# Graph layer and mixture of experts: expert weights fetched during the last row tile, row numbers copied one split later, doubled weight chunks spaced apart

### What is the reference?

```python
# x: (4096, 256), adj: (4096, 4096); layernorm over 256
mask = adj > 0
head = mask / max(sqrt(sum(mask * mask, -1)), 1e-12)
inc  = adj + head
x = x + (inc @ layernorm(x)) / sum(inc, -1)

y = layernorm(x)
p = softmax(y @ router_w.T)                 # 8 experts
w, idx = top_k(p, 2); w = w / (sum(w) + 1e-9)
h   = relu(y @ w1[e].T + b1[e])             # 256 -> 1024
out = h @ w2[e].T + b2[e]                   # 1024 -> 256
x = x + sum over the two chosen experts of w * out
```

### Which lines change?

Three things. The weights of experts 2, 4 and 3 are fetched within the last row tile, each as soon as the buffers that it overwrites are free, and those of 6, 5 and 7 behind the loop; before, all six were fetched behind the loop, in order. VectorE's copies of the row numbers for expert tiles 6 and 7 go behind the outputs of tile 2 and the split of tile 4. The row tiles that take two weight chunks are tiles 5, 9, 13 and 17, where they were 5, 7, 9 and 10; the last wait for the weights in TensorE's program gives each of the two semaphores its own full count.

```diff
         def chunks_of(t):
-            first = ([], [], [0], [1], [2], [3, 4], [5], [6, 7], [8], [9, 10], [11, 12])
-            return first[t] if t < len(first) else [t + 2] if t < NT - 2 else []
+            if t < 2:
+                return []
+            twice = min((t + 2) // 4, 5) - 1
+            c = t - 2 + twice
+            return [c, c + 1] if t % 4 == 1 and t < 18 else [c] if c < E * NCH else []
...
+                if t == NT - 1:
+                    for b in range(2):
+                        sp.wait_ge(w_in[b], W_LOADED * (b + 1))
+                    sp.wait_ge(low_ready, 2 * (NT - 1))
+                    load_expert(HE)
+                    sp.wait_ge(acc_done, NT - 2)
+                    load_expert(HE + 2)
+                    sp.wait_ge(low_ready, 2 * NT)
+                    load_expert(HE + 1)
                 if t % 2 and t >= 3:
                     p = (t - 3) // 2
                     store_rows(p)
...
-            for b in range(2):
-                sp.wait_ge(w_in[b], W_LOADED * (b + 1))
-            sp.wait_ge(low_ready, 2 * NT)
-            load_expert(HE)
-            load_expert(HE + 1)
+            sp.wait_ge(low_done, NT)
+            sp.wait_ge(u_ready, 2 * NT)
+            load_expert(6)
             sp.wait_ge(acc_done, NT)
-            sp.wait_ge(u_ready, 2 * NT)
-            for e in range(HE + 2, E):
-                load_expert(e)
+            load_expert(5)
+            load_expert(7)
             store_rows(NPAIR - 1)
...
             h_parts(1, 1)
+            outputs(1, 0)
+            h_parts(2, 0)
             tokens(3, 0)
             tokens(3, 1)
-            outputs(1, 0)
-            h_parts(2, 0)
             outputs(1, 1)
...
             for b in range(2):
-                pe.wait_ge(w_in[b], W_LOADED * E // 2)
+                pe.wait_ge(w_in[b], W_LOADED * (E // 2 + b))
             hidden(PAIR_LAST, 0)
```

### What does the profiler show before the change?

The page is one execution under the profiler, slowest core; times in us unless marked ns, Lnnn a source line. Parts: engine busy times, 40 slices in busy tenths (PEclk is TensorE's granted clock), DMA queues, the critical chain, the costliest instruction groups (busy, mean ns, idle before and its releaser), DMA issues.

```text
span 938.1 us, 24434 instructions
## 1 busy us (share of the span) xinstructions
PE 881.9 (94%) x8296; PEld 782.0 (83%) x8297; DVE 726.2 (77%) x1573; ACT 610.8 (65%) x839; POOL 296.4 (32%) x225
## 2 busy tenths in 40 slices
PE   0889999999999999999999976999999999999996
PEld 0678888878888888888888865889898998898875
DVE  7999999999999999999998835755555555555553
ACT  4899999988999999999983431333344333343332
POOL 1000002205013050040505644454555544554432
PEclk9999999999999999999999997999999999999998
DMA  9835656796886878867644994232233322232322
GB/s 342 296 129 176 230 190 239 184 364 177 272 298 163 296 181 270 285 178 275 201 141 133 267 244 79 31 63 45 45 50 46 54 50 45 45 46 41 51 36 24
DMA packets 62266, 147.29 MB, mean 157 GB/s; under 512 B 13792, under 2 KB 39776, under 8 KB 52352
## 3 DMA queue, kind: packets, MB, share of 16 engines
q1 hardware_dynamic: 46448, 127.53, 43.4%
q0 software_dynamic: 15760, 19.02, 12.4%
HBM read 115.33 MB, written 31.19 MB: 156 GB/s over the span
## 4 chain that ended last, share of the span: by engine, by line
PE 71%; DVE 14%; DMA 7%; ACT 3%; issue 3%; SPq 1%; POOL 1%; POOLq 0%; DVEq 0%; ACTq 0%
PE PS L1336 8%; PE PS L1329 8%; PE PS L1317 8%; PE PS L1349 7%; PE PS L1473 7%; PE PS L1512 6%; PE PS L1514 6%; PE PS L1513 6%; PE PS L1475 6%; PE PS L1474 6%; DVE W L874 4%; DVE W L905 2%; DVE W L899 2%; DMA table<-entry,slots 2%; PE PS L1490 2%
## 5 line engine op out<-in xcount | busy, mean ns | idle before, releaser
L764 ACT ACTIVATE R<-PS,b 128x256 f32<-128x256 f32 (+1 forms) x320 | 126.4, 446 | 255.0 <-PE PS L1475 253.4
L571 POOL DMA_INDIRECT out<-stage,dest x71 | 123.6, 1741 | 168.8 <-DVE stage L1177 102.3
L536 POOL DMA_INDIRECT table<-entry,slots x64 | 92.1, 1439 | 255.2 <-DVE slots L1003 238.2
L1512 PE MATMUL PS<-W,R 128*128 x568 | 156.0, 275 | 15.6 <-DVE stage L1177 13.0
L1473 PE MATMUL PS<-R,W 128*128 128x256 f16 (+1 forms) x608 | 156.8, 261 | 0.1
L1475 PE MATMUL PS<-R,W 128*128 128x256 f16 (+1 forms) x608 | 156.8, 261 | 0.0
L1474 PE MATMUL PS<-R,W 128*128 128x256 f16 (+1 forms) x608 | 156.0, 260 | 0.0
L1513 PE MATMUL PS<-W,R 128*128 x568 | 155.8, 274 | 0.0
L1514 PE MATMUL PS<-W,R 128*128 x568 | 155.7, 274 | 0.0
L874 DVE SCALAR_TENSOR_TENSOR W<-W 128x2048 f16<-128x2048 f32 x64 | 145.7, 2282 | 3.5 <-ACT W L643 3.5
L1329 PE MATMUL PS<-R,W 128*128 128x257 f16 x1024 | 123.1, 277 | 3.0 <-ACT R L617 3.0
(11 more groups left out here) (207 smaller groups left out, 1252.2 us busy)
## 6 DMA issues: line engine op xcount, KB each, us to landing
W<-adj_u SPq DMA_DIRECT2D x64, 1024.0 KB, 8.0
stage<-w_all SPq DMA_DIRECT2D x32, 512.0 KB, 5.4
W<-w_split SPq DMA_DIRECT2D x12, 1024.0 KB, 15.2
w_split<-stage_h SPq DMA_DIRECT2D x24, 256.0 KB, 3.2
w_split<-stage_l SPq DMA_DIRECT2D x24, 256.0 KB, 3.5
W<-x SPq DMA_DIRECT2D x4, 1024.0 KB, 9.9
x1t<-x SPq DMA_DIRECT2D x16, 256.0 KB, 3.0
xn_rows<-xnt_hl SPq DMA_DIRECT2D x16, 256.0 KB, 8.0
```

The lines of the kernel that those rows point to most:

```text
L764: ins = act.activation(h32[:, f * n:(f + 1) * n], h1[q][:, (f % 2) * n:(f % 2 + 1) * n], ACT.Relu, scale=H_UP / (W_UP * CUR_UP), bias=b1[: ...
L1512: pe.matmul(o, hh[b][:, fs], w2h, start=(f == 0), stop=False)
```

### What were the times without the change?

| | |
|---|---|
| median of 3 runs | 942.39 us (942.29 to 943.42) |
| the profiled execution | 940.29 us, span 938.1 us |
| TensorE busy | 881.9 us (94%) |
| VectorE busy | 726.2 us (77%) |
| ScalarE busy | 610.8 us (65%) |
| GpSimd busy | 296.4 us (32%) |
| mean granted clock of TensorE | 0.988 |

### What did the forecast say?

The prediction took TensorE, at full clock almost without a gap in the expert stage, as the bound, so its idle time moves the end. 14.7 + 3 - 1.5 = 16.2 us gained gave 926.2 us, range 921 to 933.

### Faster or slower?

Run time went down by 1.6%.

The changed kernel takes 928.04 us in the median (926.0 to 929.79, 4 runs), the kernel before 942.9 us beside it (942.29 to 943.48, 4 runs). The ratio is 0.9842, with a 95% interval of 0.9819 to 0.9864: 14.9 us less.

A forecast was written before the change was run, and what follows sets the result against it.

The forecast's parts named there:

- The gap of 12.96 us and its slow restart vanish: Expert stage, tile 6: TensorE's wait at 557 us and the 0.66 clock from 571 to 576 us go, 14.7 us gained.
- Two causes, the late list and the copy in front of the output, attacked at once: Tile 6: output step and one split no longer follow the copy; loads start about 20 us earlier; within the 14.7 us.
- Spacing the row tiles that take two chunks of weights saves 3 us: Row-tile stage around 200 us: most of a 2.2 us wait and 1.8 us of slow clock goes, 3 us gained.
- The weight loads, now earlier, disturb the gathers of the first expert tiles: First gathers, issued from about 496 to 510 us, meet the early loads: 1.5 us charged against the gain.
- The sum: Whole kernel: 14.7 + 3 - 1.5 = 16.2 us gained, so 926.2 us.
- The strongest way to slower: Tile 0's gathers land at about 516 us, TensorE stands some 9 us, tile 6's list stays late: 945 us; slower 0.04.

### Why was the prediction right?

The prediction was a gain of 16.2 us, to 926.2 us; measured were 928.0 us. The main cause of the gain is one gap of TensorE that is gone: from the rows of expert tile 5 turned (transposed) to those of tile 6 the kernel before took 26.06 us, the changed one 10.93 us, about what the tiles around it take.

- *The gap of 12.96 us and its slow restart vanish: 14.7 us.* Right, and it measured 15.1 us. VectorE had waited 19.28 us in a copy for the list of tile 6's row numbers, which was late, and the output step that TensorE needed stood behind that copy in VectorE's program. On a second chip the same stretch fell from 24.38 to 10.92 us (the copies and the fetch as before, then both moved).
- *Two causes, the late list and the copy in front of the output, attacked at once.* Right, and each could be measured by itself. On a chip where the kernel before takes 935.7 us, moving the copies behind one output and one split, alone, gave 10.4 us; fetching the weights early, alone, gave 6.3 us; both gave 11.2 us. They do not add up, because they remove the same gap. The order is the stronger half: with it alone the last scatter into the table from which the list is read still needed 13.59 us to land, but TensorE had over 10 us of work to do meanwhile and stood only 3.31 us. That the fetch adds anything to the order is not shown: the ratios, 0.9885 (0.9863 to 0.9907) for the order alone and 0.9881 (0.9861 to 0.9901) for both, cannot be told apart. In the traces the fetch closes those 3.31 us and their slow restart and costs 1.9 us in front of tile 2. With the early fetch alone the scatter landed after 5.01 us, and TensorE still stood 2.17 us and lost 3.3 us in front of tile 2.
- *Spacing the row tiles that take two chunks of weights saves 3 us.* Wrong: this is the term that was mis-sized. The spacing alone has a ratio of 0.9989 (0.9975 to 1.0002), 1.0 us of 935.7 and perhaps nothing. In the two traces the row-tile stage is equally long within 0.1 us. The prediction took a wait of 2.2 us and a clock of 0.91 behind it for lost time that ends with its cause. The clock was not tied to the chunks: it fell to 0.91 in one of four traces with the chunks as before and in one of four with them spaced. The wait was put on a chunk's load; with the chunks moved, a load of the adjacency matrix, 9.61 us long with the spacing alone and 10.14 us in the changed kernel, ended the wait at the same place. In each of these chains SyncE had first waited for a store of result rows to land (12.56 us before, 12.74 and 13.29 us with the spacing) and issued these loads only behind it. That this is what makes them late, and not the place of the chunks, is likely but not shown, for no run moved that wait. A worth of the spacing that appears only beside the other two changes is not excluded either: with the chunks put back the changed kernel had a ratio of 0.9881 on one chip, unchanged 0.9842 at the result and 0.9853 on another chip.
- *The weight loads, now earlier, disturb the gathers of the first expert tiles: 1.5 us.* The mechanism was right, the size was not: 3.6 us, all of it between the turn of tile 0's rows and that of tile 2's (16.64 us before, 20.27 us after). The gathers for tiles 0 and 1 landed 4.0 us after their issue before and 7.5 us after the change (medians of the four for the high parts), while the DMA engines' busy share from 500 to 510 us rose from 0.35 to 1.00. TensorE then waited 1.57 us for tile 1's rows and 0.80 us more before its first layer, and ran at a granted clock of 0.57 from 513 to 517 us, which loses 4 x 0.43 = 1.7 us. With only one expert fetched so early, this stretch took what it took before, 16.70 us. The Trainium skill, page "DMA: Bandwidth & Descriptors", section "Queues, rings and completion order", says that each DMA engine takes turns between the queues that have work for it, packet by packet. The 4.0 us that became 7.5 fit that; the turns themselves are in no trace here.
- *The sum.* The traces give 15.1 - 3.6 = 11.5 us and differ by 11.6 us in span. The medians differ by 14.9 us at the result and by 12.2 us when both kernels were timed again. The two wrong terms, 2 to 3 us too much for the chunks and 2.1 us too little for the gathers, err in the same direction, so by the traces the gain is 4.6 us smaller than forecast; that the time at the result came within 2 us of the forecast is in part luck, owed to the kernel before, whose timed executions were longer there than its profiled one. What those 2 to 3 us are stays open. On the chip of the single changes the sum closes for the order and the fetch together: the stretch of 24.38 us became 10.92, 1.9 us were lost in front of tile 2, which leaves some 11.5 us, and 11.2 us were measured.
- *The strongest way to slower: the gathers as late as the scatter had been, a stop of some 9 us, and the list still late.* It did not happen: the gathers landed 7.5 us after their issue, for the 14.80 us of that scatter, TensorE stood 2.4 us, and the list was in time.

### What carries over to other kernels?

In a program that runs in order, look at what stands behind each wait: an engine that waits for data of a later tile should first have done all that an earlier tile needs from it. Here two moved lines of VectorE's program did that and gave 10.4 us by themselves, and the stretch from the turn of tile 0 to that of tile 2, where the early fetch cost 1.9 to 3.7 us, kept its 16.7 us. Moving a block of transfers earlier moves its traffic as well, so look which small, urgent transfers are in flight at the new place and price them as they land under such traffic, here 7.5 us for 4.0. A wait inside a stage whose engines are all nearly full need not be a reserve: here it returned under another releaser when its first cause was moved. Follow the chain past the transfer that ends a wait, to what its issuer was waiting for; and look at several traces of a kernel before a slow clock is booked as a gain.

### What was not expected of the hardware?

A wait of the same length cost the clock once and not the other time. In the changed kernel TensorE waited 1.57 us and then 0.80 us around the turn of tile 1, and its clock fell to 0.57, near the lower level of 1.2 GHz; with the chunks put back, it waited 1.46 us and 0.87 us at the same place, and the clock stayed at full speed, 2.4 GHz. TensorE's timeline and the window behind it in the changed kernel, then in the one with the chunks put back:

```profile
511.42 0.62 PE L1500 MATMUL PS<-ident,stage_h 128*128 128x128 f16 x8 [1.57 <-DMA stage_h<-xn_rows,tok]
512.85 0.28 PE L1483 MATMUL PS<-stage,W 128*128 128x256 f16 x1 [0.80 <-issue]
...
513.00:517.00 4.00, 4.00 (x23) 2.88 (x22) 0.00 (x0) 1.24 (x5) 0.00 (x0) 0.57 1.00 391
```

```profile
509.56 0.62 PE L1496 MATMUL PS<-ident,stage_h 128*128 128x128 f16 x8 [1.46 <-DMA stage_h<-xn_rows,tok]
511.05 0.28 PE L1479 MATMUL PS<-stage,W 128*128 128x256 f16 x1 [0.87 <-issue]
...
511.00:515.00 4.00, 3.95 (x43) 3.45 (x44) 0.81 (x5) 2.22 (x7) 0.00 (x0) 1.00 1.01 337
```

The one did 23 matmuls in 4 us, the other 43 (some of these are shorter ones; the first 24 of the first layer took 4.45 and 2.82 us), and the stretch from tile 0 to tile 2 cost 3.6 us more than before in the one and 1.9 us in the other. What decides it is not shown here; as an estimate from these two, a wait of about 2.4 us is worth either its length or its length and 1.7 us.
